# Selecting the last edge's value with three bfloat16 matmuls in a graph layer

### What does this kernel compute?

```python
h = jnp.maximum(_layernorm(x, axis=-1), 0.0)
def step(carry, a):
    mask = a != 0
    masked = jnp.where(mask[:, :, None], x[None, :, :], neg)
    m = jnp.max(masked, axis=1)
    has_nbr = jnp.any(mask, axis=1)
    out = jnp.where(has_nbr[:, None], m, jnp.zeros((), x.dtype))
    return (carry, out)
x = x + _L1_gnn_ref(h, adj)
```

### Which lines change?

The scan's value is split in three bfloat16 parts. ScalarE writes the high part; VectorE subtracts it from the value in PSUM, in place; ScalarE writes the middle part; VectorE subtracts that and writes the low part. The selection is three bfloat16 matmuls for a block, added up in PSUM, with OL in bfloat16. Sb and OL have four buffers instead of three, and the selection and the output come one step later.

```diff
-        Sb = sbl("Sb", [P, 3, Q * P])
-        OL = sbl("OL", [P, 3, Q, P])
+        Sb = sbl("Sb", [P, DEEP, 3, Q * P], BF16)
+        OL = sbl("OL", [P, DEEP, Q, P], BF16)
...
         def _(act):
             for g, (n0, w) in enumerate(GROUPS):
+                back = ps[:, BACK[g % 3], 0:w * P]
 
                 act.wait_ge(back_done, g + 1)
-                if g >= 3:
-                    act.wait_ge(pool_done, ends_to(sum(GROUPS[g - 3]) - 1))
-                nc.scalar.copy(Sb[:, g % 3, 0:w * P], ps[:, BACK[g % 3], 0:w * P]).then_inc(sb_ready, 1)
+                if g >= DEEP:
+                    act.wait_ge(pool_done, ends_to(sum(GROUPS[g - DEEP]) - 1))
+                nc.scalar.copy(Sb[:, g % DEEP, 0, 0:w * P], back).then_inc(high_ready, 1)
+                act.wait_ge(rest_ready, g + 1)
+                nc.scalar.copy(Sb[:, g % DEEP, 1, 0:w * P], back).then_inc(mid_ready, 1)
...
-                    g, (n0, w) = step - 2, GROUPS[step - 2]
-                    pe.wait_ge(sb_ready, g + 1)
+                if 0 <= step - 3 < len(GROUPS):
+                    g, (n0, w) = step - 3, GROUPS[step - 3]
+                    pe.wait_ge(mid_ready, g + 1)
+                    pe.wait_ge(low_ready, g + 1)
                     pe.wait_ge(ol_ready, g + 1)
...
-                        last = nc.tensor.matmul(ps[:, 5 + i % 2, 0:P], OL[:, g % 3, q, :], Sb[:, g % 3, q * P:(q + 1) * P],
-                                                start=(m in FIRSTB), stop=(m in LASTB))
+                        for part in range(3):
+                            last = nc.tensor.matmul(ps[:, 5 + i % 2, 0:P], OL[:, g % DEEP, q, :], Sb[:, g % DEEP, part, q * P:(q + 1) * P],
+                                                    start=(m in FIRSTB and part == 0), stop=(m in LASTB and part == 2))
...
+                if 0 <= step - 2 < len(GROUPS):
+                    g, (n0, w) = step - 2, GROUPS[step - 2]
+                    dve.wait_ge(mid_ready, g + 1)
+                    V.tensor_tensor(Sb[:, g % DEEP, 2, 0:w * P], ps[:, BACK[g % 3], 0:w * P], Sb[:, g % DEEP, 1, 0:w * P], ALU.subtract
+                                    ).then_inc(low_ready, 1)
+                if step < len(GROUPS):
+                    g, (n0, w) = step, GROUPS[step]
+                    if g >= DEEP:
+                        dve.wait_ge(pool_done, ends_to(sum(GROUPS[g - DEEP]) - 1))
                     for q in range(w):
-                        last = V.tensor_scalar(OL[:, g % 3, q, :], iota[:, 0:P], meta[:, n0 + q, 2:3], last_q[:, n0 + q:n0 + q + 1],
+                        last = V.tensor_scalar(OL[:, g % DEEP, q, :], iota[:, 0:P], meta[:, n0 + q, 2:3], last_q[:, n0 + q:n0 + q + 1],
                                                ALU.is_equal, ALU.mult)
                     last.then_inc(ol_ready, 1)
-                if step >= 2:
-                    n0, w = GROUPS[step - 2]
+                if 0 <= step - 1 < len(GROUPS):
+                    g, (n0, w) = step - 1, GROUPS[step - 1]
+                    back = ps[:, BACK[g % 3], 0:w * P]
+                    dve.wait_ge(high_ready, g + 1)
+                    V.tensor_tensor(back, back, Sb[:, g % DEEP, 0, 0:w * P], ALU.subtract).then_inc(rest_ready, 1)
+                if step >= 3:
+                    n0, w = GROUPS[step - 3]
```

More of the change, by code:

```diff
@@ L1661, in edge_max @@
         BACK = (3, 4, 7)
+        DEEP = 4
         SIZES = [Q] * ((NB - 6) // Q) + [Q // 2] * ((NB - 2 - (NB - 6) // Q * Q) // 2)
@@ L1675, in edge_max @@
         ones_ready, tr_done = sem("ones_ready"), sem("tr_done")
-        scan_done, back_done, sb_ready, ol_ready, pool_done, pool_used, out_ready, stored, miss_done, mchain = (
-            sem("scan_done"), sem("back_done"), sem("sb_ready"), sem("ol_ready"), sem("pool_done"), sem("pool_used"),
+        high_ready, rest_ready, mid_ready, low_ready = sem("high_ready"), sem("rest_ready"), sem("middle_ready"), sem("low_ready")
+        scan_done, back_done, ol_ready, pool_done, pool_used, out_ready, stored, miss_done, mchain = (
+            sem("scan_done"), sem("back_done"), sem("ol_ready"), sem("pool_done"), sem("pool_used"),
             sem("out_ready"), sem("stored"), sem("miss_done"), sem("mchain"))
@@ L1723, in _ @@
             nc.tensor.matmul(ps[:, 6, 0:3], onesf[:, :], missed[:, 0:3], start=True, stop=True).then_inc(miss_done, 1)
-            for step in range(len(GROUPS) + 2):
+            for step in range(len(GROUPS) + 3):
                 if step < len(GROUPS):
@@ L1737, in _ @@
                     if g >= 3:
-                        pe.wait_ge(sb_ready, g - 2)
+                        pe.wait_ge(low_ready, g - 2)
                     for q in range(w):
@@ L1741, in _ @@
                     last.then_inc(back_done, 1)
-                if 0 <= step - 2 < len(GROUPS):
-                    g, (n0, w) = step - 2, GROUPS[step - 2]
-                    pe.wait_ge(sb_ready, g + 1)
+                if 0 <= step - 3 < len(GROUPS):
+                    g, (n0, w) = step - 3, GROUPS[step - 3]
+                    pe.wait_ge(mid_ready, g + 1)
+                    pe.wait_ge(low_ready, g + 1)
                     pe.wait_ge(ol_ready, g + 1)
@@ L1802, in _ @@
                                          ).then_inc(scan_done, 1)
-                    if g >= 3:
-                        dve.wait_ge(pool_done, ends_to(sum(GROUPS[g - 3]) - 1))
+                if 0 <= step - 2 < len(GROUPS):
[7 more added lines that the diff above has]
+                        dve.wait_ge(pool_done, ends_to(sum(GROUPS[g - DEEP]) - 1))
                     for q in range(w):
-                        last = V.tensor_scalar(OL[:, g % 3, q, :], iota[:, 0:P], meta[:, n0 + q, 2:3], last_q[:, n0 + q:n0 + q + 1],
+                        last = V.tensor_scalar(OL[:, g % DEEP, q, :], iota[:, 0:P], meta[:, n0 + q, 2:3], last_q[:, n0 + q:n0 + q + 1],
                                                ALU.is_equal, ALU.mult)
                     last.then_inc(ol_ready, 1)
-                if step >= 2:
-                    n0, w = GROUPS[step - 2]
+                if 0 <= step - 1 < len(GROUPS):
[5 more added lines that the diff above has]
+                    n0, w = GROUPS[step - 3]
                     for m in range(n0, n0 + w):
```

### What does the profiler show before the change?

How to read it: one execution, slowest core, us unless ns; L and a number is a source line. 1 busy time by engine, 2 the same in 40 slices (tenths; PEclk the granted TensorE clock), 3 DMA queues, 4 the chain that set the end, 5 groups by cost and what they waited for, 6 DMA issues and landing times. The chain is left out here.

```text
span 485.7 us, 6739 instructions
## 1 busy us (share of the span) xinstructions
PE 308.7 (64%) x2029; PEld 229.2 (47%) x2029; DVE 319.8 (66%) x1261; ACT 142.7 (29%) x333; POOL 328.2 (68%) x362
## 2 busy tenths in 40 slices
PE   0948358668798789768646453095546555664674
PEld 0833225156454437535445442084546454564563
DVE  7996895559888675958885553297534545464553
ACT  1653323122525444362765322011101111010101
POOL 7971773721777776777677757477777777777770
PEclk9988598668978968797977565569786886678759
DMA  7997789986899999998229512112222222322221
GB/s 243 412 397 294 295 281 335 408 339 262 293 369 401 405 395 404 403 405 310 65 75 344 184 36 70 50 49 59 56 61 59 66 60 64 75 66 72 72 70 46
DMA packets 30742, 101.38 MB, mean 209 GB/s; under 512 B 7088, under 2 KB 15792, under 8 KB 22512
## 3 DMA queue, kind: packets, MB, share of 16 engines
q1 hardware_dynamic: 17536, 76.85, 40.7%
q0 software_dynamic: 9344, 19.75, 15.4%
q10 hardware_dynamic: 3824, 4.33, 2.6%
HBM read 94.45 MB, written 6.98 MB: 209 GB/s over the span
## 5 line engine op out<-in xcount | busy, mean ns | idle before, releaser
L782 POOL DMA_INDIRECT G<-wh_table,idx x146 | 147.3, 1009 | 89.1 <-issue 43.0
L1707 POOL DMA_INDIRECT G<-h_table,idx x126 | 119.4, 947 | 38.4 <-issue 38.4
L1801 DVE TENSOR_TENSOR_SCAN S<-adjf,S,psf 128x512 f32<-128x512 bf16 (+2 forms) x38 | 45.9, 1209 | 69.6 <-PE psf L1732 65.9
L991 PE MATMUL psf<-adjf,packw 128*128 128x512 f16 x256 | 77.5, 449 | 18.7 <-ACT psf L807 9.3
L1717 ACT COPY Sb<-psf 128x512 f32<-128x512 f32 (+2 forms) x39 | 21.8, 559 | 151.3 <-PE psf L1740 151.3
L1732 PE MATMUL psf<-identf,G 128*128 128x128 f32 x126 | 26.6, 343 | 59.6 <-DMA G<-h_table,idx 59.6
L1146 PE MATMUL psf<-G,OQ 128*128 128x132 f32 x292 | 52.9, 340 | 13.9 <-issue 8.5
L1752 PE MATMUL psf<-Sb,OL 128*128 128x128 f32 x292 | 55.2, 349 | 1.3 <-ACT Sb L1717 0.6
L1146 PEld LDWEIGHTS psf<-G,OQ 128*128 128x128 f32 x292 | 46.9, 242 | 17.6 <-issue 16.3
L1752 PEld LDWEIGHTS psf<-Sb,OL 128*128 128x128 f32 x292 | 51.5, 263 | 2.3 <-issue 1.2
L991 PEld LDWEIGHTS psf<-adjf,packw 128*128 128x128 f16 x256 | 25.6, 108 | 55.8 <-issue 17.0
(11 more groups left out here) (192 smaller groups left out, 516.8 us busy)
## 6 DMA issues: line engine op xcount, KB each, us to landing
adjf<-in_adj_dram SPq DMA_DIRECT2D x64, 1024.0 KB, 12.1
adjf<-keep_table SPq DMA_DIRECT2D x4, 960.0 KB, 9.6
G<-wh_table,idx POOLq DMA_INDIRECT x146
out_dram<-rows_out SPq DMA_DIRECT2D x32, 64.0 KB
G<-h_table,idx POOLq DMA_INDIRECT x126, 2.6
wh_table<-OQ ACTq DMA_DIRECT2D x5, 272.0 KB, 10.6
xsf<-in_x_dram SPq DMA_DIRECT2D x4, 256.0 KB, 5.9
wh_table<-OQ ACTq DMA_DIRECT2D x6, 136.0 KB, 7.5
```

The lines of the kernel that those rows point to most:

```text
L782: pool.indirect_dma_start(G[:, plan.at[k] + b, :], None, wh_table, bass.IndirectOffsetOnAxis(ap=idx[:, n:n + 1], axis=0)).then_inc(gathere ...
L991: nc.tensor.matmul(o, packw[:, k, :], bits, start=(k == 0), stop=False)
L1707: pool.indirect_dma_start(line_of(g, q), None, h1_table, bass.IndirectOffsetOnAxis(ap=idx[:, n0 + q:n0 + q + 1], axis=0)).then_inc(line_in ...
L1801: V.tensor_tensor_scan(S[:, g % 3, 0:w * P], flags[:, n0 * P:(n0 + w) * P], ps[:, g % 3, 0:w * P], start, ALU.mult, ALU.max).then_inc(scan ...
```

### What were the times without the change?

| what | value |
|---|---|
| profiled execution's time | 487.29 us |
| its span | 485.7 us |
| PE busy | 308.7 us |
| VectorE busy | 319.8 us |
| ScalarE busy | 142.7 us |
| GpSimd busy | 328.2 us |

### What was predicted before the run?

GpSimd's gathers were taken to bound stage two, leaving only the tail exposed: hops and push, less what matmuls and PE queue give back, add +0.6 to +1.2 us to 486.0 us. Forecast 486.9 us, range 485.9 to 489.0.

### What happened to the run time?

Run time went up by 0.99%.

The changed kernel took 491.29 us (median of 10 runs, 490.01 to 495.54), the kernel before 487.13 us in the same set (median of 10, 485.26 to 489.11). The ratio is 1.0099, 95% interval 1.0068 to 1.013: slower by about 1%, or 4.2 us by the medians and 4.8 us by the ratio. The profiled executions have spans of 489.3 and 485.7 us.

The account below looks back on a forecast made before the run.

Parts of the forecast that it names:

- GpSimd's gathers set the pace of stage two: Stage two: one gather line per 1.24 us, 126 lines; added VectorE work, at most 3.5 of 5 us, stays hidden.
- three more hops of the last group: Tail after the last gather: the last one-block group's chain gains three hops of 0.2 to 0.3 us, about 0.85 us.
- a push from the group before: Tail: the same ScalarE-VectorE ping-pong of the preceding group may delay the last group's chain by 0.3 us.
- The bfloat16 matmuls and cheaper selectors: Tail: bfloat16 matmuls and a shorter PE queue before the last transposes give back 0.2 to 0.4 us.
- The rival: Stage two: faster 16-bit VectorE writes hold up GpSimd, 0.1 us on some 32 groups, 490 us; chance of slower 0.26.

### Why was the prediction wrong: the tail was priced as one group's chain?

The main cause: the change gives VectorE two subtractions for each group, and with the last groups VectorE can't keep up, so the last scan starts 2.55 us later after the last gather than before. The changed kernel took 491.29 us against 487.13 (ratio 1.0099, interval 1.0068 to 1.013), and the stretch from the start of the last gather to the end of the last output went from 5.36 to 9.30 us. With the subtractions and second copies left out in the last six of 39 groups alone it took 487.05 us, ratio 0.9994 (0.9968 to 1.002) to the kernel before: within that interval everything lost was lost there.

**GpSimd's gathers set the pace of stage two, and more work behind them is hidden there.** Right, with the load a little low: two subtractions at 0.6 us each, taken from ScalarE's copy of 0.59 us, were to bring VectorE to at most 3.5 us in the 5 us of a group. They took 0.73 and 0.67 us, and VectorE rose from 10.42 to 14.69 us in a window of 20 us, 3.7 us in 5. The gathers kept 944 ns each and 156.2 us from first to last start (156.5 before).

**The tail grows by three more hops of the last group, with a push from the group before: +0.6 to +1.2 us.** This is the step that failed. It priced the chain of the last one-block group and, with 0.3 us, one neighbour, and so let that group's scan start as soon after the last gather as before. But the tail is a queue: the last four-block groups, two groups of two and two of one go through VectorE in program order, and since the subtractions lag behind the scans, four-block subtractions of 0.67 to 0.69 us stand between the scans of the two-block groups. From the last four-block group's scan to the last scan VectorE needed 3.66, 2.48, 2.21 and 1.65 us, 10.0 together, though the lines for these scans are issued within 7.5 us; before, the same scans took 7.0 us. So the last scan starts 5.87 us after the last gather instead of 3.32: +2.55 us, a term that the sum lacked. With the same subtractions written to scratch, so that no selection waits for them, this interval was 5.89 us and the time 0.56% (0.26 to 0.86) above before. So that part is VectorE's load, and needs nobody to wait for the results.

**The hops themselves.** They were forecast at 0.85 us, with 0.3 us for a push from the group before. Here the mechanism was right and the sizes were somewhat low. From the last scan's start to the end of the last output the changed kernel takes 3.43 us against 2.04, +1.39 us, in three parts:

- The last group's first copy starts 1.41 us after the scan instead of 0.90: +0.51 us (forecast 0.3). Its back transpose had ended at 479.79 us, but ScalarE first made the second copy of the group before, which waited for that group's subtraction, and came to it at 480.34 us.
- From that copy to the weight load of the last selection it is 1.33 us (480.34 to 481.67) instead of 0.32 (478.26 to 478.58): +1.01 us (forecast 0.85).
- From the weight load to the start of the output it is 0.40 us instead of 0.53: -0.13 us.

With the subtractions cut to one column and every hand-over kept, the stretch behind the last scan was 2.73 us, 0.69 more than before, and the time 0.36% (0.05 to 0.68) above before. So the hand-overs are a second, smaller cause. The two parts measured alone, 0.56% and 0.36%, fit the whole of 0.99%, but with intervals of 0.3% to either side that is no proof that they add up. The traces say that they don't quite: the hand-overs alone put off the last scan by 0.49 us, while with the load at full size they add nothing to it (5.87 against 5.89 us).

**The selection's extra step costs nothing.** It wasn't in the sum, rightly: with the selection and the output one step later, four buffers instead of three and nothing else changed, the kernel took 487.41 us, ratio 0.999 (0.9961 to 1.0018).

**The bfloat16 matmuls and cheaper selectors give back 0.2 to 0.4 us.** Less came back. The last group's selection gave back 0.13 us, as above. Ahead of the last scan faster matmuls shorten nothing, since from 468.93 us on the scans wait for VectorE's queue and not for PE, which had paced most of the tail before. The 146 selectors kept VectorE busy for 37.1 us instead of 40.6, with a mean of 342 ns instead of 347: in the tail that is 0.53 us instead of 0.58 for two and 0.31 instead of 0.32 for one. The Trainium skill (VectorE: DVE Perf Modes, "The perf-mode tier table") gives this kind of operation up to four elements a cycle with 16-bit operands in SBUF, and up to two with float32, at 2048 elements. The rows of these 128-column instructions, with an int16 source and a bfloat16 destination, show 9% less busy time.

**The rival: 16-bit writes hold up GpSimd, 490 us.** Its time was close to the measured 491.29 us by luck, for its mechanism was absent: the longest gather of stage two took 981 ns after the change and 1052 before.

In the two profiled executions the spans differ by 3.6 us: the last gather came 0.98 us earlier in the changed one, its tail was 3.94 us longer, and it spent 0.64 us more between the last output and the end. The first and last of these weren't tried: the last gather's start also moved between 473.1 and 474.1 us among the other kernels' traces, and the stretch behind the last output between 6.3 and 7.9 us, and what sets them stays open.

### What carries over to other kernels?

Work that a slow producer hides is hidden only while the producer runs. When the groups shrink at the end, the time per group of each in-order engine has to be set against the rate at which the last groups arrive, with all that lags behind from bigger groups: add up that engine's whole queue after the last arrival, not the chain of the last group. Where a cheaper form is paid for with work on that engine, the old form may be kept for the last groups. Here that took the loss away (487.05 us against 487.4 for the kernel before, ratio 0.9994) and gained nothing, since TensorE, which the cheaper form relieves, doesn't set the pace while the gathers run.

### What did the runs show of the hardware?

Cutting a VectorE subtraction with a PSUM operand from 512 columns to one brings it from 725 to 175 ns in the in-place form, and from 666 to 136 ns in the form that writes SBUF; at 128 columns it is still 293 and 292 ns. So at 128 columns about half of such an instruction doesn't shrink with the columns. A block's share of the in-place subtraction is 181 ns in a group of four (725 over four) and 293 ns in a group of one: shrinking the groups at the end shortens each hop, but makes VectorE's queue dearer for each block. What other group sizes would give in time wasn't tried. The Trainium skill (VectorE: DVE Perf Modes, "The TRN2 errata") says of instructions that read SBUF that many small tiles each pay a latency that a large tile pays once. The subtractions read one operand from SBUF, and the rows agree that there is such a fixed part; they don't show what it is made of.

The means come from these rows, first of the one-column kernel from 315 to 486 us:

```profile
L1829 DVE TENSOR_TENSOR psf<-psf,Sb 128x1 f32<-128x1 f32 x39 | 6.8, 175 | 0.2 <-ACT Sb L1720 0.2
L1815 DVE TENSOR_TENSOR Sb<-psf,Sb 128x1 bf16<-128x1 f32 x39 | 5.3, 136 | 0.5 <-ACT Sb L1722 0.3
```

and of the changed kernel from 477 us on:

```profile
L1828 DVE TENSOR_TENSOR psf<-psf,Sb 128x128 f32<-128x128 f32 x2 | 0.6, 293 | 0.0
L1814 DVE TENSOR_TENSOR Sb<-psf,Sb 128x128 bf16<-128x128 f32 x2 | 0.6, 292 | 0.5 <-ACT Sb L1722 0.3
```
